# A four-layer mixture of experts on one core: bias sums in pairs between products, combine weights turned one product later, w2 rounded by ScalarE in place of Pool

## What was changed

The sixteen bias sums of a "sum" step, one block between `hidden(3)` and `project(2)` before, are issued in eight pairs: four between the matmul pairs of `project(2)`, four between the chunks of the next step's `hidden(0)`. The transpose of the combine weights moves from before that `hidden(0)` to behind it, in every step, and ScalarE's copy of them moves behind the gelu of that expert. The rounding of w2 moves from Pool to ScalarE, one expert at a time in the "split" step and all four behind the first gelu at the start; Pool keeps the subtraction. VectorE reads the bias sums two operations later. Some semaphores are merged, in the mixture and in an earlier block, with the same order of work.

```diff
+            def sum_biases(layer, turn_, some=range(E * F)):
+                if some[0] == 0:
+                    pe.wait_ge(w1_in, 16 * (layer + 1))
+                    pe.wait_ge(turn_free, turn_)
+                for n in some:
+                    e, f = n // F, n % F
+                    last = pe.matmul(turn_bank[:, n:n + 1], w1[:, e, f * P:(f + 1) * P],
+                                     k.vec[:, bass.ds(layer * E + (V_B + e), 1)], start=True, stop=True)
+                if some[-1] == E * F - 1:
+                    last.then_inc(turn_full, 1)
...
+            def hidden(s, layer, par, e, x_turned, between):
+                if x_turned is not None:
+                    pe.wait_ge(turn_free, x_turned)
                 pe.wait_ge(w1_split, layer * E + (e + 1))
                 for f in range(F):
...
                       .then_inc(hidden_ring.full, 1)
+                    between(f)
...
+                def project(e, between=lambda f: None):
+                    if e == 0:
+                        pe.wait_ge(turn_free, turn_of(kind, s, layer, "x"))
...
                         pe.matmul(bank[:, :], w2_lo[:, e, chunk], h_hi[e % 2][:, f, :], start=False, stop=False)
+                        between(f)
...
+                def bias_pair(n):
+                    if kind == "sum":
+                        sum_biases(layer + 1, job("bias"), range(2 * n, 2 * n + 2))
...
-                hidden(s, layer, par, 3)
-                if kind == "sum":
-                    sum_biases(layer + 1, job("bias"))
-                project(2)
-                if more:
+                hidden(s, layer, par, 3, None, nothing)
+                project(2, lambda f: bias_pair(f))
+                if more:
+                    hidden(s + 1, next_layer, 1 - par, 0, job("xh") + 1, lambda f: bias_pair(F + f))
                     turn_weights(s + 1, job("cw"))
-                    hidden(s + 1, next_layer, 1 - par, 0)
                 project(3)
...
+            def round_w2(layer, e, read):
+                act.wait_ge(w2_in, 16 * (layer + 1))
+                if read is not None:
+                    act.wait_ge(y_ring.full, read)
+                act.activation(w2_hi[:, e, :], w2[:, e, :], ACT.Copy).then_inc(w2_high, 1)
...
                 gelu(0, 0, 0)
+                for e in range(E):
+                    round_w2(0, e, None)
...
                 spread(s, par, 1)
+                high_w2(0)
...
                 spread(s, par, 2)
-                if more:
-                    copy_weights(1 - par, turn_of(kind, s, layer, "cw"))
+                high_w2(1)
+                if more:
                     act.wait_ge(bias_sum, s + 2)
                     gelu(s + 1, 1 - par, 0)
+                    copy_weights(1 - par, turn_of(kind, s, layer, "cw"))
+                high_w2(2)
                 spread(s, par, 3)
+                high_w2(3)
...
-            def split_w2(layer, e):
-
-                pool.tensor_copy(w2_hi[:, e, :], w2[:, e, :]).then_inc(w2_high, 1)
+            def low_w2(layer, e):
+
                 pool.wait_ge(w2_high, layer * E + (e + 1))
                 pool.tensor_tensor(w2_lo[:, e, :], w2[:, e, :], w2_hi[:, e, :].bitcast(F32), ALU.subtract).then_inc(w2_split, 1)
...
                 low(s, 3, 0)
                 low(s, 3, 3)
+                weight(2)
+                if more:
+                    low(s + 1, 0, 0)
                 if kind == "sum":
                     keep_biases(layer + 1, job("bias"))
-                weight(2)
-                if more:
-                    low(s + 1, 0, 0)
+                if more:
                     low(s + 1, 0, 2)
                     low(s + 1, 0, 3)
                 weight(3)
```

More of the change, by code:

```diff
@@ L680, in layer1 @@
         scale_bank = bank[7]
-        per_head_done, spread_done, iota_done, abs_ready, exp_done, log_ready, scale_ready, scale_spread, scale_kept, split_ready, w_ready, \
+        per_head_done, spread_done, abs_ready, log_ready, scale_ready, scale_spread, scale_kept, split_ready, w_ready, \
             hi_ready, sums_ready, z_ready, g_ready, dve_setup, dve_own, summed_step = (sem(n) for n in (
-                "per_head_done", "spread_done", "iota_done", "abs_ready", "exp_done", "log_ready", "scale_ready",
+                "per_head_done", "spread_done", "abs_ready", "log_ready", "scale_ready",
                 "scale_spread", "scale_kept", "split_ready", "w_ready", "hi_ready", "sums_ready", "z_ready", "g_ready", "dve_setup", "dve_own",
@@ L780, in first @@
                 act.wait_ge(abs_ready, 1)
-                act.activation(ab_log[:, :], ab_abs[:, :], ACT.Exp, scale=-1.0).then_inc(exp_done, 1)
-                act.wait_ge(exp_done, 1)
+                act.activation(ab_log[:, :], ab_abs[:, :], ACT.Exp, scale=-1.0).then_inc(log_ready, 1)
+                act.wait_ge(log_ready, 1)
                 act.activation(ab_log[:, :], ab_log[:, :], ACT.Ln, bias=1.0).then_inc(log_ready, 1)
@@ L806, in first @@
                 head_mask(pool, spread_done, spread[:, :], True)
-                pool.iota(pos_int[:, :], [[1, N]], base=1, channel_multiplier=0).then_inc(iota_done, 1)
+                pool.iota(pos_int[:, :], [[1, N]], base=1, channel_multiplier=0).then_inc(spread_done, 1)
                 pool.sem_inc(summed_step, DEEP)
@@ L867, in scales @@
                 ab = k.alpha_beta
-                dve.wait_ge(log_ready, 1)
+                dve.wait_ge(log_ready, 2)
                 setup.link(dve.scalar_tensor_tensor(ab_abs[:, :], ab[:, :], 0.0, ab_log[:, :], ALU.max, ALU.add))
@@ L874, in denominators @@
             def denominators():
-                dve.wait_ge(iota_done, 1)
+                dve.wait_ge(spread_done, 4)
                 setup.link(dve.tensor_copy(pos[:, :], pos_int[:, :]))
@@ L1753, in layer2_mixture @@
         turn_full, turn_free, cw_parted, select_step = (sem(n) for n in ("turn_full", "turn_free", "cw_parted", "select_step"))
-        tie_done, xc_ready, x_high, h_high, low_dve, low_pool, centred, sigma_ready, cw_ready, bias_sum, bias_kept, acc_step, \
+        xc_ready, x_high, h_high, low_dve, low_pool, centred, sigma_ready, cw_ready, bias_sum, bias_kept, acc_step, \
             acc_ready, dve_own, w1_in, w1_high, w1_split, w2_in, w2_high, w2_split = (
-                sem(n) for n in ("tie_done", "xc_ready", "x_high", "h_high", "low_dve", "low_pool", "centred", "sigma_ready",
+                sem(n) for n in ("xc_ready", "x_high", "h_high", "low_dve", "low_pool", "centred", "sigma_ready",
                                  "cw_ready", "bias_sum", "bias_kept", "acc_step", "acc_ready", "dve_own", "w1_in", "w1_high",
@@ L1858, in ahead @@
                 turn_weights(0, AHEAD["cw"])
-                hidden(0, 0, 0, 0)
-                pe.wait_ge(select_step, 6)
-            def hidden(s, layer, par, e):
+                hidden(0, 0, 0, 0, None, lambda f: None)
+                pe.wait_ge(select_step, 8)
+            def hidden(s, layer, par, e, x_turned, between):
+                if x_turned is not None:
+                    pe.wait_ge(turn_free, x_turned)
                 pe.wait_ge(w1_split, layer * E + (e + 1))
@@ L1872, in hidden @@
                       .then_inc(hidden_ring.full, 1)
+                    between(f)
             def body(kind, s, layer, b, par):
-                def project(e):
+                def project(e, between=lambda f: None):
+                    if e == 0:
+                        pe.wait_ge(turn_free, turn_of(kind, s, layer, "x"))
                     bank, turn_ = weight_ring.job(s, par, e)
@@ L1894, in job, with nothing @@
                     return turn_of(kind, s, layer, name)
+                def nothing(f):
+                    pass
+                def bias_pair(n):
+                    if kind == "sum":
+                        sum_biases(layer + 1, job("bias"), range(2 * n, 2 * n + 2))
                 more = kind != "last"
                 next_layer = layer + 1 if kind == "split" else layer
-                hidden(s, layer, par, 1)
+                hidden(s, layer, par, 1, None, nothing)
                 if more:
@@ L1902, in body @@
                 turn_out(s, 1 - par, job("out"))
-                hidden(s, layer, par, 2)
+                hidden(s, layer, par, 2, None, nothing)
                 if more:
@@ L1971, in ahead @@
             def ahead():
-                act.wait_ge(select_step, 2)
+                act.wait_ge(select_step, 4)
                 high_x(0, AHEAD["xh"])
@@ L1982, in body, with high_w2 @@
                 next_layer = layer + 1 if kind == "split" else layer
+                def high_w2(e):
+                    if kind == "split":
+                        round_w2(layer + 1, e, y_ring.job(s, par, e)[1])
                 gelu(s, par, 1)
@@ L2021, in ahead @@
                 ln.gpsimd_rstd(pool, 0, k.minus_half[:, :])
-                tie_mask(pool, tie_done, tie_before, E)
+                tie_mask(pool, select_step, tie_before, E)
                 spread = v[:, :, 0:P]
```

(39 more changed lines are left out.)

## The computation

```python
def _moe_layer(x, rw, rb, g, b, w1, b1, w2, b2):
    logits = jnp.einsum('bsh,he->bse', x, rw) + rb
    probs = jax.nn.softmax(logits, axis=-1)
    vals, idx = jax.lax.top_k(probs, K)
    vals = vals / vals.sum(axis=-1, keepdims=True)
    mu = x.mean(axis=-1, keepdims=True)
    xc = x - mu
    xhat = xc * jax.lax.rsqrt((xc * xc).mean(axis=-1, keepdims=True) + EPS)
    xe = xhat[None] * g[:, None, None, :] + b[:, None, None, :]
    h = jax.nn.gelu(jnp.einsum('ebsh,ehf->ebsf', xe, w1) + b1[:, None, None, :], approximate=False)
    y = jnp.einsum('ebsf,efh->ebsh', h, w2) + b2[:, None, None, :]
    expert_out = x[None] + y
    comb = jnp.einsum('bsk,bske->bse', vals, jax.nn.one_hot(idx, E, dtype=x.dtype))
    return jnp.einsum('bse,ebsh->bsh', comb, expert_out)
x = hidden_states
for l in range(L):      # L = 4 layers, E = 4 experts, K = 2 chosen
    x = _moe_layer(x, router_w[l], router_b[l], ln_g[l], ln_b[l], w1[l], b1[l], w2[l], b2[l])
```

## Where the time went without the edit

| | before |
|---|---|
| three executions | 2510.89, 2513.91, 2514.34 us |
| profiled execution: time, span | 2511.54 us, 2509.8 us |
| mean granted TensorE clock | 0.942 |
| busy share: TensorE, VectorE, ScalarE, Pool | 87%, 76%, 62%, 34% |
| a wide matmul of the mixture (L1885 and L1886, 512 columns), mean | 398 and 397 ns |
| rounding of a 128x512 tile on ScalarE (L1957), mean | 628 ns |

### One profiled run, no edit

How to read it: one execution, slowest core, us unless ns; L and a number is a source line. 1 busy time by engine, 2 the same in 40 slices (tenths; PEclk the granted TensorE clock), 3 DMA queues, 4 the chain that set the end, 5 groups by cost and what they waited for, 6 DMA issues and landing times. The chain is left out here.

```text
span 2509.8 us, 42158 instructions
## 1 busy us (share of the span) xinstructions
PE 2187.9 (87%) x11340; PEld 1454.7 (58%) x11340; DVE 1896.6 (76%) x4319; ACT 1558.0 (62%) x3013; POOL 854.5 (34%) x748
## 2 busy tenths in 40 slices
PE   5889778777999989699989999999997588888878
PEld 3444445543333333388878877887886355656547
DVE  4778888877887788487788777768876677777756
ACT  2444322215777777578768867877886366666654
POOL 1222133340000000255565655546555233333331
PEclk8999998987999999899999999999998699999989
DMA  3000000000000000110010001000000000000001
GB/s 84 1 0 0 1 0 0 0 1 1 1 2 0 1 0 0 34 34 0 1 34 0 0 1 34 0 0 1 1 0 1 17 18 21 19 21 19 22 5 34
DMA packets 22491, 25.77 MB, mean 10 GB/s; under 512 B 4029, under 2 KB 12874, under 8 KB 22346
## 3 DMA queue, kind: packets, MB, share of 16 engines
q1 hardware_dynamic: 18314, 20.79, 3.1%
q10 hardware_dynamic: 4032, 3.38, 0.5%
HBM read 13.67 MB, written 2.10 MB: 6 GB/s over the span
## 5 line engine op out<-in xcount | busy, mean ns | idle before, releaser
L1442 ACT ACTIVATE a_probs<-a_bank 128x512 f32<-128x512 f32 (+3 forms) x1024 | 480.1, 521 | 178.2 <-PE a_bank L1257 84.4
L1963 ACT ACTIVATE moe_h<-moe_bank,moe_bias 128x512 f32<-128x512 f32 x512 | 344.7, 681 | 89.2 <-PE moe_bank L1871 88.8
L1639 DVE TENSOR_REDUCE a_maxima<-a_best_scores 128x2 f32<-128x1024 f32 x256 | 304.1, 1222 | 76.6 <-PE a_best_scores L1236 76.5
L2009 POOL TENSOR_TENSOR moe_h_lo<-moe_h,moe_h_hi 128x512 fp32r<-128x512 f32 x192 | 285.1, 1492 | 192.5 <-ACT moe_h_hi L1957 192.5
L2123 DVE TENSOR_TENSOR moe_h_lo<-moe_h,moe_h_hi 128x512 fp32r<-128x512 f32 x320 | 236.8, 757 | 144.4 <-ACT moe_h_hi L1957 144.4
L1957 ACT ACTIVATE moe_h_hi<-moe_h 128x512 fp32r<-128x512 f32 x512 | 307.4, 628 | 48.9 <-DVE moe_v L2173 48.9
L1635 DVE CUSTOM_DVE_ANT_0 a_best_scores<-a_best_scores,a_after_q 128x512 f32<-128x512 f32 (+3 forms) x512 | 240.0, 519 | 119.0 <-PE a_best_scores L1233 113.2
L1271 PE MATMUL a_bank<-a_probs,a_vaug 128*32 128x512 f32 (+3 forms) x2048 | 240.7, 543 | 9.7 <-ACT a_oT L1404 6.3
L128 POOL TENSOR_TENSOR all_ln_rstd<-all_ln_var,all_minus_half 128x4 f32<-128x4 f32 x74 | 75.8, 1025 | 458.9 <-DVE all_ln_var L117 454.5
L1869 PE MATMUL moe_bank<-moe_x_hi,moe_w_hi 128*128 128x512 f32 x512 | 212.4, 415 | 0.1
L1871 PE MATMUL moe_bank<-moe_x_hi,moe_w_lo 128*128 128x512 f32 x512 | 204.0, 399 | 0.0
(11 more groups left out here) (324 smaller groups left out, 4760.8 us busy)
## 6 DMA issues: line engine op xcount, KB each, us to landing
a_k_one<-a_k_st SPq DMA_DIRECT2D x128, 64.0 KB, 2.0
moe_w<-L_ffn_w SPq DMA_DIRECT2D x4, 1024.0 KB, 5.4
out<-all_x SPq DMA_DIRECT2D x8, 256.0 KB, 2.3
load_raw<-L_ffn_We SPq DMA_DIRECT2D x1, 512.0 KB
all_w<-L_ffn_w ACTq DMA_DIRECT2D x2, 256.0 KB
all_w_hidden<-L_attn_W_hidden ACTq DMA_DIRECT2D x1, 256.0 KB
load_raw<-L_attn_qkv_w SPq DMA_DIRECT2D x1, 192.0 KB
load_raw<-L_attn_W_qkv SPq DMA_DIRECT2D x1, 192.0 KB
```

What stands on the lines that cost most here:

```text
L1442: act.activation(probs[kt][:, h, weights(kt, rows(kt))], bank[:, rows(kt)], ACT.Exp, scale=SCALE)\
L1639: last = dve.tensor_reduce(maxima[ug % 2][:, qt, h0:h1 + 1, ROW_MAX], bank, AX_X, ALU.max)
L1963: act.activation(h[:, f, :], bank[:, :], ACT.Gelu, bias=bias[par][:, e * F + f:e * F + f + 1])\
L2009: pool.tensor_tensor(h_lo[e % 2][:, f, :], h[:, f, :], h_hi[e % 2][:, f, :].bitcast(F32), ALU.subtract)\
```

## A guess before measuring

TensorE was taken to bound the mixture's plain steps, leaving gains only at three layer changes: 3 x (1.5 + 1.5) = 9 us, less a little for new waits, giving 2506 us, range 2496 to 2513.

## Measured

Run time stayed within half a per cent, down by 0.49%.

| | before | after |
|---|---|---|
| median (lowest to highest, six executions each) | 2512.4 us (2506.84 to 2515.25) | 2500.07 us (2495.66 to 2502.16) |
| ratio, 95% interval | | 0.9951 (0.9936 to 0.9966) |
| profiled execution's span | 2509.8 us | 2498.7 us |
| mixture, from TensorE's first transposes of x to its last transposes of the output | 898.4 us | 886.2 us |

The change saves 12.3 us by the medians and 11.1 us between the two profiled executions. All of it lies in the mixture: 12.2 us there, and what is left of the span is 1611.4 us before and 1612.5 us after.

What follows compares the result with a forecast made beforehand.

Steps and rivals of the forecast that it cites:

- Plain steps have nothing to give: Mixture's plain steps: TensorE is busy all 22.00 us of a 22 us window, so the new order removes no idle time.
- The pairs give 1.5 us at each layer change: Bias-sum step: pairs hold TensorE's clock and bury 0.71 us idle time; 1.5 us gained per change after deductions.
- Taken back from that: Bias-sum step: about 0.6 us for combine weights awaiting VectorE's last-pair read, about 0.6 us for mixing narrow and wide matmuls.
- The wait for the combine weights, 2.53 us, goes, and most of it moves into the next wait: Step after the bias sums: TensorE's 2.53 us wait vanishes, mostly moving into its 4.57 us wait for VectorE's x copy.
- VectorE's chain, from the transposes of x to its copy of the next x, shrinks by about 1.5 us a change: Step after the bias sums: removing four Pool casts of about 1.08 us shortens VectorE's chain by perhaps 1.5 us.
- The removed wait and VectorE's shorter chain together give 1.5 us a change: Step after the bias sums: second 1.5 us in the sum 3 x (1.5 + 1.5), one per layer change.
- VectorE is busy without a break up to its copy of x: Step after the bias sums: VectorE has no break before copying x, so most of the removed 2.53 us wait moves there.
- The start of the mixture costs nothing: Mixture start: ScalarE's roundings delay the first second-layer product by some 1.5 us, inside a later wait, so nothing.

## Looking back

### Why the prediction was right in its direction and a third too small

The main cause is TensorE's clock at the three layer changes. With the sixteen bias sums put back into one block, and everything else of the change kept, the kernel took 2513.6 us (ratio to the kernel before 1.0006, 0.999 to 1.0021), so without the pairs nothing of the gain is left. In windows of 16 us from the bias sums on, the granted clock was 0.89, 0.79 and 0.79 before the change and 1.00 at all three with the pairs; TensorE was busy for 15.3 to 15.4 us of each in both. By those clocks some 8.5 us of work were lost at the three blocks before, an estimate. With the block put back the clocks were 0.68, 0.79 and 0.79, some 11.8 us by the same estimate, and some 3 us of waits came with it. The forecast was 2506 us with a range of 2496 to 2513; 2500.1 us was measured against 2512.4 before, 12.3 us gained where about 8 were forecast.

Point by point:

- *Plain steps have nothing to give.* Right: they take 25.5 to 25.6 us before and after, with the transposes of the combine weights in either place.
- *The pairs give 1.5 us at each layer change.* The mechanism was right and the size wrong. The step from one transpose of x to the next shrank by 1.54, 3.17 and 3.16 us. The term was sized from the first change alone, where the block ran in 3.73 us and the clock fell only behind it; at the second and third the block itself took 4.98 and 5.26 us, since the clock fell inside it. This term, 7.9 us over the three changes where 4.5 were forecast, is what made the forecast too small; the second and third block in the trace of before, 1.6 us longer each in their intervals, would have given most of the difference.
- *Taken back from that: 0.6 us for VectorE's reading of the last pair, 0.6 us for mixing narrow and wide matmuls.* The first is right: TensorE waits 0.56 us. The second was too dear: a step with the pairs takes 30.2 us, a plain one 25.56, so with the 0.56 us off the eight pairs cost 4.1 us, 0.35 more than the block at full clock.
- *The wait for the combine weights, 2.53 us, goes, and most of it moves into the next wait, for VectorE's copy of x.* Right. With only the combine weights moved in the kernel before, that wait was gone, the next one was 6.74 us instead of 4.57, and the time was 2513.5 us, no faster than before. Their place in the change is another one: the bank carries the bias sums before the combine weights, so pairs within the next step's hidden products need the weights to come later. The pairs without the move were not run.
- *VectorE's chain, from the transposes of x to its copy of the next x, shrinks by about 1.5 us a change when Pool's casts of w2 go, as three of VectorE's subtractions took 4.50 us beside them.* The step that failed. The chain shrank by 0.76, 0.74 and 1.17 us, at the first change from 35.7 to 34.9. The reading behind it was wrong: 3.3 of the 4.50 us lay beside Pool's subtractions and not its casts. These subtractions stay, and the three took 5.17 us after the change; elsewhere two took 1.39. What got shorter at the first change was elsewhere: a rounding of w1 went from 1.55 us to 0.47 and two other subtractions from 2.38 to 1.28. Yet put back on Pool, with the rest kept, the casts cost 1.1 to 1.3 us more of TensorE's wait at each change, and the kernel took 2504.9 us.
- *The removed wait and VectorE's shorter chain together give 1.5 us a change.* The sum is right by luck: 4.3 us over three changes where 4.5 were forecast. At the first two changes it was 0.8 and 0.7 us. The third gave 2.8 us, of which 1.6 came from wide matmuls at 0.63 us that ran behind the removed wait there in the kernel before, and the forecast did not have them.
- *VectorE is busy without a break up to its copy of x.* Not quite: in the trace of before VectorE ran nothing for 1.6 us ahead of that copy's statistics at each of the first two layer changes, marked "issue", and the forecast passed over them. When the low parts of w1 were left out, the splitting ended earlier, but the gap grew to 4.13 us and TensorE still waited 4.46 us. With the layer loop written out the gap was gone, the wait fell from 5.59 to 3.88 us at these two changes and the kernel took 2490.5 us; at the third change, where the loop ends, there was no gap with the loop either. The Trainium skill, "Runtime: NRT & Kernel Launch", section "Instruction fetch mechanics", says that a taken branch to code that is not at hand forces a fetch of it before the engine goes on. The run without the jump agrees. Why the gap was longer in the other run, where it fell together with the load of the next w1, was not tried.
- *The start of the mixture costs nothing.* Right: the first product with w2 waits 1.42 us for w2's low part, and the first two steps together take 59.8 us where they took 60.0.

What stays open is how the parts add up. The pairs are worth 13.5 us by the medians and 15 us in the profiled mixture with the other two parts there, but the change as a whole only 12.2, because the block cost more in the profiles once the weights came later. The clock was then down for longer at one of the three changes, and TensorE waited 0.89 us more for VectorE's reading of the sums at each. With the combine weights alone moved, the interval around the block also grew, by 1.6 us at two changes. How long it stays down after a block differed from change to change and from kernel to kernel, and one profile for each does not settle what decides it.

### What to carry to other kernels

Many short matmuls of one column in a row cost more here than their own time: look at the granted clock and at the length of the matmuls behind them, at every place where they occur, and spread them between wide products where the order allows it. A wait taken away on the busiest engine is a gain only if what it next waits for comes sooner as well. Gaps that the trace marks "issue" at the end of a loop are costs like any other; here writing the loop out removed them.

### What the runs showed of the hardware that was not expected

A block of sixteen narrow sums lowered TensorE's clock also where nothing was idle: placed behind another product, it left the granted clock at 0.79, 0.89 and 0.79 in 16 us windows, in the first of them with TensorE busy all the time. The same sums in pairs between wide products left it at 1.00. This held in every kernel run here: in the four with a block the clock of a 16 us window around it was 0.68 to 0.89 at all twelve layer changes, and in the four with pairs 1.00 at all twelve. And a loop's jump back showed on VectorE as two gaps of 1.66 and 2.15 us, the second well behind the first; both went when the loop was written out.
